# Four graph layers on one core: layer 0 in feature tiles, layer 1's batch norms and scatter in one stage

**Profiler page.** One profiled execution on the slowest core, in us unless ns is written; L12 is line 12 of the kernel. 1 busy time (PEld: TensorE's weight loads), 2 busy tenths in 40 slices (PEclk: granted clock), 3 DMA queues, 4 the chain that ended last, 5 costly groups with the idle time before them and its releaser, 6 DMA issues. The chain is left out here.

```text
span 6166.9 us, 39841 instructions
## 1 busy us (share of the span) xinstructions
PE 2168.9 (35%) x7897; PEld 1437.7 (23%) x7897; DVE 4491.6 (73%) x8668; ACT 1522.4 (25%) x2906; POOL 4500.5 (73%) x4334
## 2 busy tenths in 40 slices
PE   0000000000523340000666677733347766776221
PEld 0000000000411120000444456533324443443110
DVE  9999996899488769994899688867756766764110
ACT  0000000120311130011233233345545544553000
POOL 7777777778677734877777677577767767775777
PEclk9999999999955565555788788866569988987555
DMA  1111111111277713133444334356654544553110
GB/s 45 28 30 35 29 28 31 23 23 21 65 115 124 113 29 87 43 86 94 106 107 109 65 66 64 56 96 103 103 78 84 89 80 78 88 86 80 49 49 20
DMA packets 646170, 416.98 MB, mean 68 GB/s; under 512 B 357903, under 2 KB 603572, under 8 KB 645671
## 3 DMA queue, kind: packets, MB, share of 16 engines
q0 software_dynamic: 138304, 87.62, 17.4%
q1 hardware_dynamic: 488060, 299.07, 16.6%
q10 hardware_dynamic: 19562, 27.75, 1.4%
HBM read 229.31 MB, written 187.45 MB: 68 GB/s over the span
## 5 line engine op out<-in xcount | busy, mean ns | idle before, releaser
L983 POOL DMA_INDIRECT gin_ring<-tab,QB x784 | 792.0, 1010 | 241.9 <-issue 238.4
L983 POOL DMA_INDIRECT c_ring<-tab,QB x784 | 769.0, 981 | 242.7 <-issue 238.3
L1829 PE MATMUL c_psU<-spline,c_hzT 97*128 97x288 f32 x1568 | 555.5, 503 | 231.1 <-DVE c_V L1784 223.3
L1547 POOL DMA_INDIRECT nodes<-H,a_out x392 | 436.8, 1114 | 184.5 <-issue 183.5
L983 POOL DMA_INDIRECT sort_ring<-in_x_dram,sort_raw x392 | 435.1, 1110 | 119.9 <-issue 119.2
L983 POOL DMA_INDIRECT l_ring<-in_x_dram,a_own x376 | 429.7, 1143 | 118.6 <-issue 114.3
L983 POOL DMA_INDIRECT sort_ring<-xe_tab,b_place x392 | 422.0, 1076 | 122.7 <-issue 119.2
L983 POOL DMA_INDIRECT l_ring<-agg_tab,QA x392 | 405.9, 1036 | 119.3 <-issue 119.3
L2745 POOL DMA_INDIRECT out_dram<-out_rowr,b_out x392 | 387.2, 988 | 141.4 <-issue 119.1
L983 POOL DMA_INDIRECT c_ring<-a_tab,b_place x392 | 391.5, 999 | 121.4 <-issue 118.2
L1829 PEld LDWEIGHTS c_psU<-spline,c_hzT 97*128 97x128 f32 x1568 | 342.8, 233 | 362.7 <-issue 195.3
(11 more groups left out here) (651 smaller groups left out, 7585.0 us busy)
## 6 DMA issues: line engine op xcount, KB each, us to landing
a_tab<-l1s_rows SPq DMA_DIRECT2D x49, 468.0 KB, 3.1
tab<-c_rows SPq DMA_DIRECT2D x147, 128.0 KB, 2.5
x_lin<-c_ring SPq DMA_DIRECT2D x49, 256.0 KB, 3.2
c_din<-dst_lin SPq DMA_DIRECT2D x98, 128.0 KB, 2.8
c_ring<-tab,QB POOLq DMA_INDIRECT x784, 3.3
c_ring<-tab SPq DMA_DIRECT2D x98, 128.0 KB, 2.9
dst_lin<-c_yd SPq DMA_DIRECT2D x98, 128.0 KB, 2.8
c_xin<-x_lin SPq DMA_DIRECT2D x98, 128.0 KB, 4.1
```

The source lines that it names most:

```text
L983: pool.indirect_dma_start(out=ring[:, at + j, :], out_offset=None, in_=table, in_offset=bass.IndirectOffsetOnAxis(ap=idx[:, w:w + 1], axis ...
L1547: pool.indirect_dma_start(out=g.nodes2, out_offset=bass.IndirectOffsetOnAxis(ap=A.out[:, w:w + 1], axis=0), in_=Z[:, w, :], in_offset=None ...
L1829: ins = pe.matmul(self.psU[i % 2][:, t, 0:288], self.hzT[c % 2][:, (2 * i + t) * P:(2 * i + t + 1) * P], w[:, :, :].rearrange("p o j -> p ...
```

**Starting point.**

| | us |
|---|---|
| median of three executions (lowest, highest) | 6178.82 (6169.66, 6179.45) |
| the profiled execution, its own time | 6168.66 |
| its span | 6166.9 |
| POOL busy, share of the span | 4500.5 (73%) |
| VectorE (DVE) busy | 4491.6 (73%) |
| TensorE busy | 2168.9 (35%) |
| ScalarE busy | 1522.4 (25%) |

**Computes.**

```python
# layer 0: edges gather at src' = dst, aggregate at dst' = src (rows of edge_index swapped)
edge_msg = relu(x[src]) + EPS
alpha = edge_softmax(beta * edge_msg, dst, n)       # per feature, over the edges of one node
h = segment_sum(edge_msg * alpha, dst, n)
h = relu(h @ W1 + b1) @ W2 + b2
# layer 1: row, col = edge_index
ef = concat([x[row], x[col]], -1)
h = relu(batch_norm(ef @ W1 + b1, gamma1, beta1))
h = relu(batch_norm(h @ W2 + b2, gamma2, beta2))
out = segment_sum(h, row, n)
```

**Patch.**

**Layer 0 in feature tiles.** The numerator lives in two tiles `nums` (128 x 8 x 392), filled from `H` by ScalarE (`lay`) and written back by ScalarE (`put_back`, the last one in four pieces). Masking, backward scan and its carry are done round by round on these tiles, one round behind the softmax; carries are split into `carry_ask`, `carry_turn` and `carry_take` (the three parts of `carry_dve`) with work in between. The product of decays is no longer a scan but an exponential of a difference of maxima. The ring of gathered rows has three buffers in place of four. ScalarE loads one table set at the start.

```diff
-    NR = 4
+    NR = 3
...
+        L, Dd, Pp = (ph.sb(n, [P, F, W]) for n in ("logit", "decay", "prod"))
+        tops, nums = ph.sb2("top", [P, F, W]), ph.sb2("num", [P, F, W])
...
+            def lay(q):
+                act.copy(nums[q % 2][:, :, :], H[:, :, q * F:(q + 1) * F].rearrange("p w f -> p f w")).then_inc(laid, 1)
+
+            def put_back(q, cols):
+                act.copy(H[:, cols, q * F:(q + 1) * F].rearrange("p w f -> p f w"), nums[q % 2][:, :, cols]).then_inc(backed, 1)
+
...
+                act.activation(Pp[:, :, :], Pp[:, :, :], ACT.Exp, scale=-1.0).then_inc(exped, 1)
                 if q:
-                    act.wait_ge(used, q)
...
+                    act.wait_ge(filled, q)
+                    put_back(q - 1, slice(0, W))
+                if q + 1 < NQ:
+                    if q:
+                        act.wait_ge(backed, q)
+                    lay(q + 1)
+                    act.wait_ge(laid, q + 2)
+                    act.wait_ge(used, q + 1)
+                    act.activation(L[:, :, :], nums[(q + 1) % 2][:, :, :], ACT.Copy, scale=g.beta[:, 0:1]).then_inc(scaled, 1)
...
+            act.wait_ge(filled, NQ)
+            for cols in quarters:
+                put_back(NQ - 1, cols)
...
             def divide(q):
+                N = nums[q % 2]
                 v.wait_ge(inverted, q + 1)
-                each(lambda f: v.tensor_tensor(H[:, :, q * F + f], Nn[:, f, :], tops[q % 2][:, f, :], ALU.mult))
-
-            for q in range(D // F):
-                M = tops[q % 2]
+                each(lambda f: v.tensor_tensor(N[:, f, :], N[:, f, :], tops[q % 2][:, f, :], ALU.mult))
+
+            def mask(q):
+                N = nums[q % 2]
+                each(lambda f: v.tensor_tensor(N[:, f, :], N[:, f, :], A.last[:, :], ALU.mult))
...
+            def spread(q):
+                N = nums[q % 2]
+                each(lambda f: v.tensor_tensor_scan(N[:, f, ::-1], notlast[:, ::-1], N[:, f, ::-1], 0.0, ALU.mult, ALU.add))
+                carry_ask(v, link, cb, [N[:, :, 0]], [sfx[:, 0:1].broadcast_to([P, F])], back=True)
+
+            def fill(q, features):
+                N = nums[q % 2]
+                each(lambda f: v.scalar_tensor_tensor(N[:, f, :], sfx[:, :], cb.carry[:, f:f + 1], N[:, f, :], ALU.mult, ALU.add), features)
...
-                e = [M[:, :, W - 1]] * 2
-                carry_dve(v, link, c, q * KG, e, [A.pfx[:, W - 1:W].broadcast_to([P, F])] * 2, kind="max")
+                carry_ask(v, link, c, [M[:, :, W - 1]] * 2, [A.pfx[:, W - 1:W].broadcast_to([P, F])] * 2)
+                if q:
+                    divide(q - 1)
+                carry_turn(v, link, c, q * KG, kind="max")
+                if q:
+                    mask(q - 1)
+                carry_take(v, link, c, q * KG)
...
+                each(lambda f: v.scalar_tensor_tensor(Pp[:, f, :], M[:, f, :], c.carry[:, f:f + 1], pneg[:, :], ALU.subtract, ALU.subtract))
+                v.sem_inc(expo, 1)
...
                 if q:
-                    divide(q - 1)
...
+                    spread(q - 1)
...
+                each(lambda f: v.tensor_tensor(N[:, f, :], L[:, f, :], N[:, f, :], ALU.mult))
+                if q:
+                    carry_turn(v, link, cb, 2 * (q - 1), back=True)
...
-                each(lambda f: v.tensor_tensor_scan(Pp[:, f, :], Dd[:, f, :], g.zerow[:, :], 1.0, ALU.mult, ALU.add))
...
+                if q:
+                    carry_take(v, link, cb, 2 * (q - 1))
+                each(lambda f: v.tensor_tensor_scan(N[:, f, :], Dd[:, f, :], N[:, f, :], 0.0, ALU.mult, ALU.add))
+                v.wait_ge(exped, 3 * q + 3)
+                carry_ask(v, link, c, [M[:, :, W - 1], N[:, :, W - 1]], [Pp[:, :, W - 1]] * 2)
+                if q:
+                    fill(q - 1, range(0, F // 2))
...
-                each(lambda f: v.scalar_tensor_tensor(Nn[:, f, :], Pp[:, f, :], c.carry[:, F + f:F + f + 1], Nn[:, f, :], ALU.mult, ALU.add))
...
-            link(v.tensor_tensor_scan(sfx[:, ::-1], notlast[:, ::-1], g.zerow[:, :], 1.0, ALU.mult, ALU.add))
-            each(lambda f: v.tensor_tensor(H[:, :, f], H[:, :, f], A.last[:, :], ALU.mult), D)
-            each(lambda f: v.tensor_tensor_scan(H[:, ::-1, f], notlast[:, ::-1], H[:, ::-1, f], 0.0, ALU.mult, ALU.add), D)
-            carry_dve(v, link, cb, 0, [H[:, 0, :]], [sfx[:, 0:1].broadcast_to([P, D])], back=True)
-            each(lambda f: v.scalar_tensor_tensor(H[:, :, f], sfx[:, :], cb.carry[:, f:f + 1], H[:, :, f], ALU.mult, ALU.add), D)
...
+            divide(NQ - 1)
+            mask(NQ - 1)
+            spread(NQ - 1)
...
                     v.wait_ge(made, k - 1)
+                v.wait_ge(backed, NQ + k // 13)
```

```diff
+            def targets():
+
+                linked = A.linked
+                link(v.tensor_scalar(linked[:, :], PB[:, :], g.NP - 0.5, None, ALU.is_lt))
...
+                link(v.tensor_tensor(to[:, :], A.pfx[:, :], A.last[:, :], ALU.mult))
+                link(v.scalar_tensor_tensor(A.out[:, :], to[:, :], FAR, A.out[:, :], ALU.mult, ALU.add))
+
+            program = itertools.chain(places(), targets())
```

```diff
-            for k in range(g.NCH):
-                if k >= NR:
-                    sp.wait_ge(made, k - NR + 1)
-                sp.dma_start(x1[k % NR][:, :, :], lin(g, g.x1_lin, k)).then_inc(xgot[k % NR], 16)
-                sp.dma_start(xs[k % NR][:, :, :], lin(g, g.xs_lin, k)).then_inc(xgot[k % NR], 16)
+            for j in range(pairs):
+                if j >= NS:
+                    sp.wait_ge(made, j - NS + 1)
+                sp.dma_start(Z[:, span(j), :], lin_pair(g, g.x1_lin, j)).then_inc(xgot[j % NS], 16)
+                sp.dma_start(xs[j % NS][:, 0:width(j), :], lin_pair(g, g.xs_lin, j)).then_inc(xgot[j % NS], 16)
...
+            sp.wait_ge(spread, 1)
...
+            for j, (a, e) in enumerate(spans):
+                act.activation(ZT[:, a:e], ZT[:, a:e], ACT.Relu, bias=b2.shift[:, :], scale=b2.scale[:, :]).then_inc(relu, 1)
+                if j >= 2:
+                    act.wait_ge(summed, 2 * (j - 1))
+                act.copy(joins(j)[:, :, 0], g.zerow[:, 0:D // 2]).then_inc(masked, 1)
+                act.copy(joins(j)[:, :, 1:width(j) + 1], over(A.same[:, span(j)], 1, D // 2)).then_inc(masked, 1)
...
+            retire(g)
             for k in range(g.NCH):
-                pool.wait_ge(made, k + 1)
+                pool.wait_ge(made, k // 2 + 1)
...
+            pool.wait_ge(sealed, 1)
+            pool.indirect_dma_start(out=g.nodes2, out_offset=bass.IndirectOffsetOnAxis(ap=A.put[:, 0:1], axis=0),
+                                    in_=ends[:, :], in_offset=None, bounds_check=g.DELTA + g.NP - 1,
+                                    oob_is_err=False).then_inc(sent[0], 16)
...
-            to = first
-            link.inc(v.tensor_scalar(linked[:, :], PB[:, :], g.NP - 0.5, None, ALU.is_lt))
...
-            scan_sum(g, v, link, c, 0, Z, A)
-            for k in range(g.NCH):
-                cols, x_, z_ = slice(k * CH, (k + 1) * CH), xs[k % NR][:, :, :], Z[:, k * CH:(k + 1) * CH, :]
-                v.wait_ge(xgot[k % NR], 32 * (k // NR + 1))
-                link.inc(v.tensor_tensor(z_, x1[k % NR][:, :, :], z_, ALU.add))
-                link(v.tensor_tensor(x_, x_, over(linked[:, cols], 2, D), ALU.mult))
...
+            for j, (a, e) in enumerate(spans):
+                cols, n, T, x_ = span(j), width(j), sums(j), xs[j % NS][:, 0:width(j), :]
+                sum_ = T[:, :, 1:n + 1].rearrange("p f w -> p w f")
+                z_ = Z[:, cols, :]
+                if j == 0:
+                    link.inc(v.memset(T[:, :, 0], 0.0))
+                else:
+                    link.inc(v.tensor_copy(T[:, :, 0], sums(j - 1)[:, :, width(j - 1)]))
+                v.wait_ge(turned, j + 1)
+                v.tensor_copy(sum_, psE[j % 2][:, 0:e - a].rearrange("p (t f) -> p t f", f=D)).then_inc(moved, 1)
+                v.wait_ge(moved, j + 1)
+                v.wait_ge(lk, link.n)
+                v.wait_ge(masked, 2 * (j + 1))
+                on = joins(j).rearrange("p f w -> p (f w)")
+                for h in range(2):
+                    t = T[:, h * (D // 2):(h + 1) * (D // 2), :].rearrange("p f w -> p (f w)")
+                    v.tensor_tensor_scan(t, on, t, 0.0, ALU.mult, ALU.add).then_inc(summed, 1)
+                v.wait_ge(xgot[j % NS], 32 * (j // NS + 1))
+                if j == 0:
+                    link(v.tensor_copy(xs0[:, :], x_[:, 0, :]))
+                link.inc(v.tensor_tensor(x_, x_, over(A.linked[:, cols], 2, D), ALU.mult))
+                v.wait_ge(summed, 2 * (j + 1))
+                link(v.tensor_tensor(z_, z_, sum_, ALU.add))
                 link(v.tensor_tensor(whole[:, cols, :], z_, over(A.last[:, cols], 2, D), ALU.mult))
                 v.tensor_tensor(z_, z_, x_, ALU.subtract).then_inc(made, 1)
+            v.wait_ge(made, pairs)
+            last = pairs - 1
```

(12 more changed lines are left out.)

281 lines of the change are left out of this document (168 added, 113 removed).

**Outcome.** The kernel now needs 1.2% less time.

Four executions of the changed kernel gave 6096.04 us (6091.15 to 6097.7), four of the kernel before 6177.2 us: a ratio of 0.9876, with a 95% interval of 0.9864 to 0.9889. I had said 6099 from a median of 6178.8. The medians lie 81 us apart; the ratio makes it 77, and its interval 69 to 84. The profiled execution took 6097.7 us (span 6095.9), against 6168.66: 71 us less by the profiles. The ten microseconds between 71 and 81 are the places of the two profiled executions among their own: the one before lies 8.5 us under the median of the kernel before, the one after 1.7 us over its own.

What follows compares the result with a forecast made beforehand. It took POOL's list of gathers and scatters as the bound in both layers. 39.4 us from layer 0 and 40.7 from layer 1 make 80.1, so 6178.8 - 80.1 = 6099 us, range 6068 to 6144.

Steps and rivals of the forecast that it cites:

- Layer 0, POOL's side: Layer 0's gathers: POOL loses 36.8 us in place of 76.2 beside VectorE's groups, so its list ends 39.4 us sooner.
- Rival B: Layer 0: POOL stays as slow beside tiles as before, only 8 us gained there, total 6130 us; chance 12%.
- Layer 0, VectorE's side: Layer 0: VectorE's tile work falls from 447.5 to 396 us and ends at 1617, 17 us ahead of POOL.
- Layer 1, the start: Start of layer 1's scatters: the first comes at 2289.5 in place of 2370.2, 80.7 us sooner.
- the targets: Stage between the layers: some 25 instructions, about 10 us of VectorE, fit in its 124 idle us; cost 0.
- (a) A second hold: Layer 1's `fill`: a second group of 32 instructions without waits holds another scatter, +25.4 us; bounds 6.4 and 27.7.
- Rival A: Layer 1's `fill`: the new group costs 6.4 us in place of 25.4, total 6093 us; chance 13%.
- (b) The span loop: Layer 1: 24.5 spans of 6.05 us beside POOL, 148 us, lose 17 us against 3.7 before: +13.3 us.
- Rivals C and D: Layer 1: VectorE is the bound, 6139 us (8%); or POOL is locked out in the span loop, 6216 us (3%).
- The list as a whole: Layer 1's scatters: start, losses and one more scatter put the last at 2884.4, 40.7 us sooner.
- VectorE's side of layer 1: Layer 1: VectorE ends at 2872.3, `B.place` lands at 2881 against POOL's 2886.9, 6 us behind POOL.
- Nothing behind layer 1: Stages after layer 1: no term in the sum, which holds only 39.4 + 40.7 us.

Runs made afterwards that it cites:

- layer 0 alone: The kernel before with only layer 0 changed (feature tiles, ScalarE's copies, three ring buffers): 6137.55 us, ratio 0.9945.
- layer 1 alone: The changed kernel with the body of `layer0_edges` from the kernel before: 6134.76 us, ratio 0.9941.

**Why the prediction was right, step by step.**

- **Layer 0, POOL's side: right.** Forecast 39.4 us, measured 38.0 (and 38.0 alone). The loss is 505.0 - 375 x 1.249 = 36.6 us, forecast 36.8. Rival B is out (its sum, 396 + 112 x 1.25 against 543, gives 7 us and not 8). The total is better than its terms. Over all rounds the four groups of scans lose 19.9 us (forecast 25.2) and contiguous `tensor_tensor` 0.8 (forecast 0). The `scalar_tensor_tensor` lose 9.3 us against 11.6, and they are six groups, not five; before the change four were contiguous and not three (L1134 was left out both times), which cancels in the difference. Against that 6.6 us are lost between the groups, for which I had nothing; before it was 3.1. Some of the closeness is luck: terms some 7 us too high cover one that was missing. The run with strided tiles shows that the account's ground is sound for `tensor_tensor` and `scalar_tensor_tensor`. Its share for strided scans (0.35, from L1154, a step of 32 floats) did not come back at a step of 8. This did no harm, since those scans were 11.5 of the 76 us.
- **Layer 0, VectorE's side: right.** 396 us forecast, 397.2 measured; end at 1617 forecast, 1617.9 measured, 16.5 us ahead of POOL's last gather.
- **Layer 1, the start: right within 3 us.** First scatter forecast near 2250, measured 2252.9; alone 79.6 us sooner in place of 80.7. From the last gather of the stage before to the first scatter it is 71.1 us in place of 151.5, 80.4 less; the rest lies ahead of it, where 392 gathers took 525.9 us in place of 524.1. That is no price of the targets: without them, in layer 0 alone, it was 527.4.
- **(a) A second hold: right**, +25.4 forecast. The two groups now hold scatters of 25.6 and 23.0 us. Rival A (13%) is out; what it had for itself, the strided scans without waits, stays true in every profile, and belongs to scans. The low bound of 6.4 us was too low: with a wait behind each instruction the first group still costs 32.0 - 16.0 x 1.286 = 11 us.
- **(b) The span loop: right in sum, wrong in its factors.** A span takes 5.4 us in place of my 6.05 (the window of 126.2 us holds the 23.5 spans behind the first). The durations of its instructions add up to 5.7 us, as I had them (5.75); I put 0.3 us of waits on top, but in the trace each starts a little before the one ahead has ended, which takes some 0.3 off. In it POOL starts (126.20 - 101.17) / 0.304 = 82 scatters, one per 1.53 us: 20 us lost, where I had 17 over 148 us. The stretch is shorter and the pitch worse than I said. Rivals C and D (11 scatters in the loop) are out.
- **The list as a whole: right.** Forecast 502.8 + 52.1 + 25.4 + 13.3 = 593.6 us from the first to the last of 392 scatters, measured 592.2; 595.0 in the second profile of the same kernel, and 594.3 in layer 1 alone.
- **VectorE's side of layer 1: the term that was mis-sized.** I had VectorE's end 12 us later than it was: 2872.3 - 39.4 = 2832.9, measured 2849.1 - 28.5 = 2820.6. The span is the cause: 24.5 x 0.68 = 17 us less, the rest a little later. VectorE and SP were not 6 us ahead of POOL but some 17, and it is why breaking up the groups brought the next stage 18 us sooner and not 6; from there on SP and VectorE ended the stage.
- **Nothing behind layer 1: not refuted.** The stretch from the next stage to the output took 2723.5 us before and 2731.3 in the changed kernel: here lie the microseconds by which the profiles say less than the medians. With one part alone it was 2725.2 and 2725.7, and with both parts all eleven profiles lie between 2727.0 and 2737.9. But the runs come from several chips, and these differ: on the one where both kinds ran side by side it is 2725.2 and 2725.7 against 2727.0 and 2727.6, some 2 us, and on another 2729.0 to 2737.9 with both parts. The stage behind layer 1 starts 78.8 us sooner by the trace, and the ratio's 69 to 84 us leave room for a few microseconds given back as well as for none; one profile a kernel is too little to say. The semaphores that are cleared one stage earlier do not explain it, since layer 1 alone has them too, at 2725.7.

**What to carry to other kernels.**

If POOL feeds indirect DMAs beside VectorE and its list ends the stage, look for rows of `scalar_tensor_tensor` with no wait between them: here a wait behind every fourth of 32 cost VectorE 0.1 us each and brought the next stage 18 us sooner. It is no rule for every instruction. 32 strided scans with no wait held nothing, and in layer 0's tiles scans and `tensor_tensor` were best with a wait behind each, `scalar_tensor_tensor` with one behind every second. Where VectorE ends the stage the sum would be another: a wait behind each instruction cost it 51 us in layer 0. Price such an edit by POOL's pitch beside each kind of instruction, over all its groups, and look at the longest DMA of a line, not at its median or at the engine's busy share: 982/984/25585 ns hid it.

**What the runs showed that I had not expected.**

- A missing wait has no fixed price: beside 32 strided `scalar_tensor_tensor` POOL starts 2 to 4 scatters in 27.7 us with no wait, 11 with every eighth, 13 to 16 with every fourth and 16 with every second. A wait behind each adds nothing to that (16, in 32 us).
- The kind of instruction matters as much as the wait: beside 32 strided scans with no wait it is 16 scatters in 27.9 us, in all fourteen profiles.
- Contiguous instructions can hold a gather too (7.64 us beside eight scans). The nine that were held started within 0.65 us of the start of their group; 21 others that did so were not held, and what decides stays open.
- In layer 0's tiles scans in pairs cost POOL much (1.82 us a gather against 1.47 over all rounds), `tensor_tensor` in pairs some (1.42 against 1.26), and `scalar_tensor_tensor` in pairs nothing. Why the kinds differ stays open.
